# Graph network layer pair: message rows scattered each to its own place by source bucket and summed in a stage of their own

## The chip, the cores and the metric

One core of one Trainium2 chip runs the kernel. The time is the device time of one execution in microseconds. The engines named below are TensorE (PE in the profile; its weight loads are PEld), VectorE (DVE), ScalarE (ACT), GpSimd (POOL) and SyncE (SP). [...]

## The reference

A graph has 6250 nodes with 160 features (64 scalars and 32 vectors of 3) and 206250 edges, sorted by destination. Every node has an edge to itself, and each drawn pair stands in both directions. Two layers run one after the other. The first (`L0_gnn`) gathers the features of an edge's source, multiplies them with weights made from 64 edge scalars and the 4 edge attributes, and sums over the edges of each destination. The second multiplies transformed features with the edge attributes and sums the messages again, this time into the row that the kernel calls the source:

```python
# second layer, per edge e: attributes e0 (1) and e1 (3), transformed node rows
m = combination of five 160-wide rows of the edge's node, weighted by (e0, e1, 1)
agg = segment_sum(m, node, n)           # 6250 x 160
out = x + update(node features, agg)    # products of all pairs of channels
```

So the second edge stage makes one row of 160 numbers for each of the 206250 edges, and has to add those rows up by an index in which the edges are not sorted.

## The kernel before

The program is a row of stages, each a block of five engine programs with a barrier behind it: `input_nodes`, `windows` (checks that the destinations of 512 edges lie close together, result in `BAD`), `messages_by_window` (first edge stage), `middle_nodes`, `second_by_window` (second edge stage), `sources_transposed` and `update_nodes`. `general_edges` is a slow path behind each edge stage that runs only if `BAD` is above 0; otherwise each engine reads `BAD` and skips it.

Edges are padded to 202 halves of 1024 (`HALVES`), or 404 groups of 512, or 1616 tiles of 128. The loops of the edge stages run 101 times (`EIT`) over two halves (`k`) of two groups (`g`) each; `q` counts groups.

In the second edge stage a group goes this way:

- SP loads the Y rows of the window, and for a whole half the relative destinations, the attributes and the source numbers, each broadcast over the partitions (`rel`, `attr`, `srow`), and the sources by lane (`src`).
- VectorE makes `OH`, the weighted one-hot of 512 edges (L1166), and `SAME`, which marks for each pair of edges of a tile whether they have the same source (L1172).
- TensorE makes the messages, four products of 160 columns (L1137). ScalarE copies them to `MS` (L1115). TensorE multiplies `SAME` with `MS` (L1147), so that each edge of a tile holds the sum over all edges of the tile with its source, together with 8 columns from which the first of them can be found.
- ScalarE copies these sums to `SUM` (L1124), one of a ring of four. It waits until the scatters of four groups ago have landed.
- VectorE works out the target rows (L1179 to L1187): the first edge of each source gets the source's row, the others a spare row.
- GpSimd issues four scatters (L1095), 128 rows of 160 numbers each, which the DMA engines add to rows of HBM. Additions into one table may not overlap, so there are six tables (`TABLES`), each with its own semaphore, and each scatter waits for the last one into its table.

The kept lines of that scatter:

```python
pool.wait_ge(table_added, count - 16)
settle(pool, turns)
nc.gpsimd.indirect_dma_start(
    scratch["R"], bass.IndirectOffsetOnAxis(ap=rows[:, 2 * k + g, t:t + 1], axis=0), SUM[:, 2 * k + g, t, 0:D], None,
    compute_op=ALU.add).then_inc(table_added, 16)
```

The six tables are cleared in pieces during the first edge stage: SP issues one of 100 clears (L458) behind the loads of each turn. In the first edge stage GpSimd issues four gathers a group (L506), TensorE, VectorE and ScalarE make messages and sums (L585, L96, L598, L534), and ScalarE stores a window of 32 rows a group (L541), which the next group's sum carries on. `sources_transposed` then loads the six tables, seven tiles of 128 nodes at a time (L1225), adds them on VectorE (L1249 to L1256), turns each tile on TensorE (L1267, L1268) and stores it for the update. Nodes lie in memory as `(p t)`: partition p holds 49 rows that follow one another.

Of the kernel before, what the change touches and what calls it, by code (L numbers as in the profile page):

```python
# [4 lines left out]
FP32 = mybir.dt.float32  # L5
# [5 lines left out]
P = 128  # L11
# [7 lines left out]
TABLES = 6  # L19
CLEAR = 3  # L20
# [139 lines left out]
def input_nodes(nc, io, scratch, SC):  # L160


    with ExitStack() as ctx:
# [23 lines left out]
        h0_rows = scratch["H0"][0:NPAD, :].rearrange("(p t) d -> p t d", t=TILES)  # L187
# [3 lines left out]
        def _(sp):  # L191
            x = io["x"].rearrange("(p t) d -> p t d", t=TILES)
            sp.dma_start(X[:, 0:NSUB, :], x[:, 0:NSUB, :]).then_inc(x0_in, 16)
            sp.dma_start(X[:, NSUB:TILES, :], x[:, NSUB:TILES, :]).then_inc(x_in, 16)
            sp.dma_start(a[:, :], io["node_attr"].rearrange("(p t) o -> p (t o)", t=TILES)).then_inc(a_in, 16)
# [146 lines left out]
def windows(nc, io, scratch, BAD, rel, delta, attr):  # L342
# [3 lines left out]
    with ExitStack() as ctx:  # L346
# [3 lines left out]
        base = sb("w_base", [P, GROUPS], I32)  # L350
        low = sb("w_low", [P, GROUPS, GT])
# [8 lines left out]
        loaded, stored, attr_in = sem("w_loaded"), sem("w_stored"), sem("w_attr_in")  # L360
        chain, first_set = sem("w_chain"), sem("w_first_set")
# [17 lines left out]
        def _(dve):  # L379
# [32 lines left out]
def messages_by_window(nc, io, scratch, BAD, rel, delta, attr):  # L412
# [3 lines left out]
    with ExitStack() as ctx:  # L416
# [38 lines left out]
        def _(sp):  # L455
            def clear(i):

                sp.dma_start(r_parts[bass.ds(i, 1), :, :].rearrange("o p d -> (o p) d"), zero[:, :]).then_inc(cleared, 16)  # L458
# [207 lines left out]
def middle_nodes(nc, io, scratch, SC, RES):  # L666
# [4 lines left out]
    with ExitStack() as ctx:  # L671
# [36 lines left out]
        t_rows = scratch["T"][0:NPAD, :].rearrange("(p t) d -> p t d", t=TILES)  # L708
        y_rows = scratch["Y"][0:NPAD, :].rearrange("(p t) d -> p t d", t=TILES)
# [12 lines left out]
        def _(sp):  # L722
# [9 lines left out]
            sp.dma_start(a[:, :], io["node_attr"].rearrange("(p t) o -> p (t o)", t=TILES)).then_inc(a_in, 16)  # L732
# [29 lines left out]
            sp.dma_start(RES[:, :, :], io["x"].rearrange("(p t) d -> p t d", t=TILES)).then_inc(x_in, 16)  # L762
# [226 lines left out]
def second_by_window(nc, io, scratch, BAD):  # L989


    MW = D + 8
    with ExitStack() as ctx:
# [4 lines left out]
        src = sb("e2_src", [P, 2, HT], I32)  # L998
        srow = sb("e2_srow", [P, 2, HT, P], I32)
# [4 lines left out]
        SAME = sb("e2_same", [P, 2, GT, P])  # L1004
        MS = sb("e2_ms", [P, 2, GT, MW])
        SUM = sb("e2_sum", [P, RING, GT, MW])
        cand = sb("e2_cand", [P, RING, GT, 8])
        first = sb("e2_first", [P, RING, GT])
        gap = sb("e2_gap", [P, RING, GT])
# [3 lines left out]
        spares = sb("e2_spares", [P, RING * GT])  # L1013
        mark = sb("e2_mark", [P, 8])
        limit = sb("e2_limit", [P, 8])
        pM = [ctx.enter_context(nc.psum_tensor(f"e2_pM{k}", [P, 2, 512], FP32)) for k in range(2)]
        pE = [ctx.enter_context(nc.psum_tensor(f"e2_pE{k}", [P, 2, 512], FP32)) for k in range(2)]
        pairs = lambda bank, width: bank[:, :, 0:2 * width].rearrange("p b (t d) -> p b t d", t=2)
        c_in, bases_in, spare_set, attr_zeroed, marked = (
            sem("e2_c_in"), sem("e2_bases_in"), sem("e2_spare_set"), sem("e2_attr_zeroed"), sem("e2_marked"))  # L1020
        src_in, srow_in, rel_in, attr_in, yw_in = (sems(f"e2_{n}_in", 2) for n in ("src", "srow", "rel", "attr", "yw"))
        oh_ready, same_ready = sem("e2_oh_ready"), sem("e2_same_ready")
        m_done, ms_ready, e_done = sem("e2_m_done"), sem("e2_ms_ready"), sem("e2_e_done")
        gap_ready, sum_ready, chain, rows_ready, turns = sem("e2_gap_ready"), sem("e2_sum_ready"), sem("e2_chain"), sem("e2_rows_ready"), sem("e2_turns")
        added = [pool_dma_sem(nc, f"e2_added{k}") for k in range(TABLES)]

        def added_by(i, m):


            table = m % 5 if m < 15 else 5  # L1030
            return added[table], 16 * (3 * i + m // 5 + 1) if m < 15 else 16 * (i + 1)

# [7 lines left out]
        def groups(eng, each, late=None, lag=1):  # L1040

            def body(i):
                for j in range(4):
                    q = 4 * i + j
                    each(q, i, j // 2, j % 2)
                    if late and not (isinstance(q, int) and q < lag):
                        late(q - lag, i if j >= lag else i - 1, (j - lag) % 4 // 2, (j - lag) % 2)

            iterate(eng, EIT, body)
            for q in range(GROUPS - lag, GROUPS) if late else ():  # L1050
                late(q, EIT - 1, q % 4 // 2, q % 2)
# [783 lines left out]
```

## Time and profile before

| | |
|---|---|
| median of 3 runs | 6628.08 us (6605.56 to 6639.46) |
| profiled execution, its own time | 6659.06 us |
| span of its trace | 6657.3 us |
| PE busy | 4353.9 us, 65% |
| DVE busy | 3353.0 us, 50% |
| ACT busy | 981.8 us, 15% |
| POOL busy | 4545.1 us, 68% |
| moved by DMA | 1063 MB, mean 160 GB/s |

The time of an execution is that of its span and a microsecond or two around it. Busy shares are averages over stages with different limits; the DMA-issuing time of GpSimd's indirect transfers counts as busy, that of the hardware queues does not. The granted clock is given as a share of 2.4 GHz, so 0.50 is 1.2 GHz.

### The profile page before, as it was taken

Reading aid. Unit: us, or ns where it says so; the run is one execution under the profiler, and the core shown is the slowest. Engines: PE = TensorE matmul, PEld = TensorE weight load, DVE = VectorE, ACT = ScalarE, POOL = GpSimd, SP = SyncE. Lnnn points to the kernel's source line nnn. Section 1 sums busy time; section 2 is a strip of 40 time slices with the busy share of each in tenths; the row PEclk is TensorE's granted clock in tenths of the full one; section 3 lists DMA queues with packets and bytes.
Section 4 is the critical chain, followed back from the end, with each engine's and each line's share of the span. In section 5 each row is a group of like instructions: output and inputs, shape, how many; then the busy total and the mean of one; then the engine's idle time right before and its main releaser. Section 6 shows DMA issues by size and latency. Waiting matters only on the chain. (4 is left out here: it accounts for less than half of the span.)

```text
span 6657.3 us, 100545 instructions
## 1 busy us (share of the span) xinstructions
PE 4353.9 (65%) x27162; PEld 2873.5 (43%) x27162; DVE 3353.0 (50%) x9626; ACT 981.8 (15%) x2167; POOL 4545.1 (68%) x3379
## 2 busy tenths in 40 slices
PE   6477888888778787555555555555555455269898
PEld 3244444444444365444544444444544444123232
DVE  5577677677677644322222222222222222269998
ACT  1011111111111143111111111111111111100000
POOL 0477777777777600888888888888888888454443
PEclk9999999898999855777776767676677666589999
DMA  4344444444444344878787778777777777688886
GB/s 178 80 117 121 116 117 117 117 117 117 117 119 117 104 147 142 171 156 160 155 162 155 157 153 157 158 158 157 157 158 158 155 157 152 177 296 303 297 300 236
DMA packets 695405, 1063.21 MB, mean 160 GB/s; under 512 B 143400, under 2 KB 500346, under 8 KB 692844
## 3 DMA queue, kind: packets, MB, share of 16 engines
q1 hardware_dynamic: 327204, 743.58, 35.5%
q0 software_dynamic: 313808, 281.85, 28.0%
q10 hardware_dynamic: 54338, 37.12, 1.8%
q8 instruction: 26, 0.43, 0.0%
q14 instruction: 29, 0.24, 0.0%
HBM read 818.30 MB, written 243.88 MB: 160 GB/s over the span
## 5 line engine op out<-in xcount | busy, mean ns | idle before, releaser
L1095 POOL DMA_INDIRECT r_tables<-e_sum,e_rows x1616 | 2553.7, 1580 | 543.2 <-issue 359.1
L506 POOL DMA_INDIRECT e_g<-h_table,e_src x1616 | 1589.0, 983 | 497.4 <-issue 476.3
L1137 PE MATMUL e_pM<-e_yw,e_oh 128*128 128x160 f32 x3232 | 887.1, 446 | 1489.1 <-DVE e_oh L1166 1487.4
L1137 PEld LDWEIGHTS e_pM<-e_yw,e_oh 128*128 128x128 f32 x3232 | 757.2, 297 | 1593.0 <-DVE e_oh L1166 1496.6
L96 DVE TENSOR_TENSOR e_pr<-e_pW,e_g 128x128 f32<-128x128 f32 (+1 forms) x4848 | 1054.2, 293 | 587.8 <-PE e_pW L585 393.3
L1179 DVE TENSOR_TENSOR e_cand<-e_sum,e_limit 128x32 f32<-128x32 f32 x404 | 78.1, 193 | 2010.4 <-ACT e_sum L1124 2010.3
L1147 PE MATMUL e_pE<-e_ms,e_same 128*128 128x168 f32 x3232 | 778.5, 405 | 3.4 <-ACT e_ms L1115 3.4
L585 PE MATMUL e_pW<-e_fc,e_hid 128*128 128x448 f32 x1616 | 763.5, 600 | 0.0
L1147 PEld LDWEIGHTS e_pE<-e_ms,e_same 128*128 128x128 f32 x3232 | 742.3, 277 | 3.7 <-ACT e_ms L1115 3.7
L1389 POOL TENSOR_TENSOR u_z<-u_rep,u_a 128x1344 f32<-128x1344 f32 x112 | 378.9, 3384 | 502.6 <-PE u_pU L1486 279.7
L1124 ACT ACTIVATE e_sum<-e_pE 128x672 f32<-128x672 f32 x404 | 295.0, 730 | 2428.6 <-DMA r_tables<-e_sum,e_rows 2425.1
L576 PE MATMUL e_pH<-e_es,e_fc 128*128 128x512 f32 x404 | 282.7, 788 | 443.6 <-DMA e_es<-in_es 441.3
L598 PE MATMUL e_pS<-e_pr,e_st 128*32 128x160 f32 x12928 | 537.5, 308 | 4.7 <-DVE e_pr L96 4.7
L598 PEld LDWEIGHTS e_pS<-e_pr,e_st 128*32 128x32 f32 x12928 | 384.3, 112 | 320.2 <-issue 223.6
L585 PEld LDWEIGHTS e_pW<-e_fc,e_hid 128*128 128x128 f32 x1616 | 335.2, 214 | 312.9 <-issue 287.3
L1483 PE MATMUL u_pU<-u_z,u_w 128*64 128x448 f32 x1568 | 365.5, 552 | 56.6 <-DVE u_zc L1417 54.3
L1411 DVE TENSOR_TENSOR u_z<-u_rep,u_a 128x1792 f32<-128x1792 f32 x112 | 368.4, 3289 | 37.2 <-DMA u_rep<-a_table 21.8
L1166 DVE SCALAR_TENSOR_TENSOR e_oh<-e_rel,e_node,e_attr 128x512 f32<-128x512 f32 x404 | 302.8, 750 | 94.8 <-issue 44.5
L534 ACT ACTIVATE e_w<-e_pS 128x160 f32<-128x160 f32 x404 | 122.5, 303 | 1303.3 <-DMA t_table<-e_w 906.1
L1172 DVE TENSOR_TENSOR e_same<-e_srow,e_src 128x512 f32<-128x512 int32 x404 | 276.9, 686 | 43.4 <-PE e_pE L1147 42.4
L1115 ACT ACTIVATE e_ms<-e_pM 128x640 f32<-128x640 f32 x404 | 282.5, 699 | 104.0 <-PE e_pM L1137 103.6
L576 PEld LDWEIGHTS e_pH<-e_es,e_fc 128*128 128x128 f32 x404 | 72.0, 222 | 485.0 <-issue 477.5
(164 smaller groups left out, 3718.4 us busy)
## 6 DMA issues: line engine op xcount, KB each, us to landing
e_rel<-rel_row SPq DMA_DIRECT2D x202, 512.0 KB, 4.5
e_srow<-in_src_row SPq DMA_DIRECT2D x202, 512.0 KB, 10.6
e_attr<-in_attr_row SPq DMA_DIRECT2D x202, 500.0 KB
u_rep<-x_table SPq DMA_DIRECT2D x112, 672.0 KB
u_rep<-a_table SPq DMA_DIRECT2D x112, 672.0 KB
e_es<-in_es SPq DMA_DIRECT2D x202, 256.0 KB
u_rep<-x_table SPq DMA_DIRECT2D x112, 448.0 KB
t_table<-e_w ACTq DMA_DIRECT2D x404, 80.0 KB
```

The lines of the kernel that those rows point to most:

```text
L96: mult = lambda o, a, b: nc.vector.tensor_tensor(o, a, b, ALU.mult)
L506: nc.gpsimd.indirect_dma_start(G[:, 2 * k + g, t, :], None, scratch["H0"], bass.IndirectOffsetOnAxis(ap=src[:, k, tile:tile + 1], axis=0)) ...
L576: nc.tensor.matmul(pH[:, :], fc1[:, :], es[:, k, :], start=True, stop=True).then_inc(hid_done, 1)
L585: nc.tensor.matmul(pW[pair][:, :], hid[:, k, P * pair:P * pair + P], fc2[:, :], start=True, stop=True).then_inc(w_done, 1)
L598: last = nc.tensor.matmul(pS[g][WIN * c:WIN * c + WIN, :], ST[:, k, GT * g + t, c, :], taken(pr, c), start=(t == 0), stop=False, skip_grou ...
L1095: nc.gpsimd.indirect_dma_start(scratch["R"], bass.IndirectOffsetOnAxis(ap=rows[:, 2 * k + g, t:t + 1], axis=0), SUM[:, 2 * k + g, t, 0:D], ...
L1137: last = nc.tensor.matmul(pM[g][:, t // 2, D * (t % 2):D * (t % 2) + D], OH[:, g, P * t:P * t + P], YW[:, k, g, :], start=True, stop=True)
L1147: last = nc.tensor.matmul(pE[g][:, t // 2, MW * (t % 2):MW * (t % 2) + MW], SAME[:, g, t, :], MS[:, g, t, :], start=True, stop=True)
L1166: nc.vector.scalar_tensor_tensor(OH[:, g, :], rel[:, k, g, :], node[:, :], attr[:, k, g, :], ALU.is_equal, ALU.mult).then_inc(oh_ready, 1)
L1389: nc.gpsimd.tensor_tensor(Z1[:, n % 2, :, :], REP[:, n % RING, 0:3, :], A1[:, hb, :, :], ALU.mult).then_inc(z1_ready, 1)
L1411: nc.vector.tensor_tensor(Z0[:, k, :, :].rearrange("p (j v) n -> p j v n", j=2), rep[:, 6:8, :].unsqueeze(2).to_broadcast([P, 2, 2, B]), A ...
L1483: nc.tensor.matmul(pU0[half, :], w, z, start=(j < 2), stop=(j >= 7 * QS - 2), skip_group_check=True)
```

## The change

The second edge stage no longer adds rows in HBM. Each message row gets a place of its own in a table `M` of 100 buckets of 2432 rows (`CAPACITY`), a bucket for each 64 nodes. The row's last column, the 161st, holds the node's number within the bucket (`lane`). The place is found on the chip: VectorE compares the four tiles' bucket numbers with 0 to 99 (`BIN`), sums them up along the tiles (`AHEAD`), TensorE multiplies the last sum with a triangular matrix and with ones (rank among the partitions, and the group's total), and VectorE adds a running `COUNT`, picks the edge's own column and forms the row number. Rows beyond a bucket's capacity would go to spare rows and set `BAD`. `SAME`, the second set of products, `SUM`, the six tables and their semaphores go; the scatter has no `compute_op`, and reads `MS` itself, now a ring of four.

A new stage `sums_transposed` loads `M` two buckets at a time, makes one-hots of the 161st column, adds the rows up with products that accumulate over 19 steps, turns and stores each tile. `sources_transposed` becomes a part of the general path, skipped like it. The clears of the first edge stage now clear `M`. `windows` works out `bucket`, `slot` and `lane` of every edge once. Nodes lie as `(t p)` everywhere: tile t holds 128 nodes that follow one another.

```diff
-TABLES = 6
-CLEAR = 3
+BUCKETS = 100
+HALF = P // 2
+CAPACITY = 19 * P
+MW = D + 1
...
-        h0_rows = scratch["H0"][0:NPAD, :].rearrange("(p t) d -> p t d", t=TILES)
+        h0_rows = scratch["H0"][0:NPAD, :].rearrange("(t p) d -> p t d", p=P)
...
-            x = io["x"].rearrange("(p t) d -> p t d", t=TILES)
+            x = io["x"].rearrange("(t p) d -> p t d", p=P)
...
+            sp.dma_start(src[:, :], io["src_lane"]).then_inc(src_in, 16)
...
+            nc.vector.tensor_scalar(number[:, :], src[:, :], 6, None, ALU.logical_shift_right).then_inc(split, 1)
+            nc.vector.tensor_scalar(within[:, :], src[:, :], HALF - 1, None, ALU.bitwise_and).then_inc(split, 1)
...
+            nc.vector.tensor_copy(bucket[:, :], number[:, :])
+            nc.vector.tensor_copy(lane[:, :], within[:, :])
+            nc.vector.tensor_scalar(slot[:, :], number[:, :], float(CAPACITY), spare[:, :], ALU.mult, ALU.subtract)
...
-        zero = sb("e1_zero", [P, CLEAR * D])
+        zero = sb("e1_zero", [P, CAPACITY // P * MW])
-        r_parts = scratch["R"].rearrange("(b p q) d -> b p (q d)", p=P, q=CLEAR)
+        m_parts = scratch["M"][0:BUCKETS * CAPACITY, :].rearrange("(b p q) d -> b p (q d)", p=P, q=CAPACITY // P)
...
@@ second_by_window, SP @@
-                wait_from(sp, same_ready, 2 * h - 2)
-                sp.dma_start(src[:, k, :], ...)
-                sp.dma_start(srow[:, k, :, :].rearrange("p t e -> p (t e)"), ...)
@@ second_by_window, GpSimd @@
+            def scatter(q, i, k, g):
+                j = 2 * k + g
+                pool.wait_ge(ms_ready, q + 1)
                 pool.wait_ge(rows_ready, q + 1)
                 settle(pool, turns)
                 for t in range(GT):
-                    pool.wait_ge(table_added, count - 16)
-                    settle(pool, turns)
+                    nc.gpsimd.indirect_dma_start(
+                        scratch["M"], bass.IndirectOffsetOnAxis(ap=rows[:, j, t:t + 1], axis=0), MS[:, j, t, :], None).then_inc(sent[j], 16)
@@ second_by_window, ScalarE @@
+                wait_from(act, sent[j], 16 * GT * i)
+                nc.scalar.activation(MS[:, j, :, 0:D].rearrange("p (b t) d -> p b t d", b=2), pairs(pM[g], D), ACT.Copy)
+                nc.scalar.activation(MS[:, j, :, D:MW], lane[:, bass.ds(GT * q, GT)].unsqueeze(2), ACT.Copy).then_inc(ms_ready, 1)
@@ second_by_window, TensorE @@
+                nc.tensor.matmul(pR[g][:, 0, :], below[:, :], AHEAD[:, g, GT, :], start=True, stop=True)
+                nc.tensor.matmul(pR[g][:, 1, :], ones[:, :], AHEAD[:, g, GT, :], start=True, stop=True).then_inc(r_done, 1)
@@ second_by_window, VectorE: counts, then the one-hot, then places of the group before @@
+                nc.vector.tensor_tensor(BIN[:, g, :, :], bins[:, :].unsqueeze(1).to_broadcast([P, GT, BUCKETS]),
+                                        bucket[:, bass.ds(GT * q, GT)].unsqueeze(2).to_broadcast([P, GT, BUCKETS]),
+                                        ALU.is_equal).then_inc(bin_ready, 1)
+                for t in range(GT):
+                    if t:
+                        dve.wait_ge(ahead_ready, GT * q + t)
+                    nc.vector.tensor_tensor(AHEAD[:, g, t + 1, :], AHEAD[:, g, t, :], BIN[:, g, t, :], ALU.add).then_inc(ahead_ready, 1)
...
+                dve.wait_ge(r_done, q + 1)
+                nc.vector.tensor_tensor(START[:, :], COUNT[:, :], pR[g][:, 0, :], ALU.add).then_inc(start_ready, 1)
+                nc.vector.tensor_tensor(COUNT[:, :], COUNT[:, :], pR[g][:, 1, :], ALU.add).then_inc(count_ready, 1)
+                nc.vector.tensor_tensor(RANK[:, :, :], AHEAD[:, g, 0:GT, :], START[:, :].unsqueeze(1).to_broadcast([P, GT, BUCKETS]),
+                                        ALU.add).then_inc(chain, 1)
+                nc.vector.tensor_tensor(HIT[:, :, :], RANK[:, :, :], BIN[:, g, :, :], ALU.mult).then_inc(chain, 1)
+                nc.vector.tensor_reduce(rank[:, :], HIT[:, :, :], AX.X, ALU.add).then_inc(chain, 1)
+                nc.vector.tensor_tensor(place[:, :], rank[:, :], slot[:, bass.ds(GT * q, GT)], ALU.add).then_inc(chain, 1)
+                nc.vector.scalar_tensor_tensor(place[:, :], rank[:, :], float(CAPACITY), place[:, :], ALU.is_lt,
+                                               ALU.mult).then_inc(chain, 1)
+                wait_from(dve, sent[j], 16 * GT * i)
+                nc.vector.tensor_scalar(rows[:, j, :], place[:, :], spare[:, :], None, ALU.add).then_inc(rows_ready, 1)
@@ sums_transposed, new: SP, VectorE, TensorE @@
+            for n in range(TILES):
+                if n >= SLOTS:                       # SLOTS = 3, RUN = 19
+                    sp.wait_ge(s_done, n - SLOTS + 1)
+                for b in range(2):
+                    sp.dma_start(MB[:, n % SLOTS, b, :, :].rearrange("p q d -> p (q d)"),
+                                 runs[2 * n + b:2 * n + b + 1, :, :].rearrange("o p d -> (o p) d")).then_inc(m_in[n % SLOTS][b], 16)
...
+                    nc.vector.tensor_tensor(OH[:, n % 2, b, :, :], MB[:, n % SLOTS, b, :, D:MW].to_broadcast([P, RUN, HALF]),
+                                            lanes[:, :].unsqueeze(1).to_broadcast([P, RUN, HALF]), ALU.is_equal).then_inc(oh_ready, 1)
...
+                for q in range(RUN):
+                    for b in range(2):
+                        last = nc.tensor.matmul(pS[n % 2][HALF * b:HALF * b + HALF, :], OH[:, n % 2, b, q, :],
+                                                MB[:, n % SLOTS, b, q, 0:D], start=(q == 0), stop=(q == RUN - 1), skip_group_check=True)
```

In `sums_transposed` ScalarE copies each tile's sum to SBUF, TensorE turns the tile before (two transposes), and ScalarE copies the turned halves and stores seven tiles at a time.

## Rows read from the trace of the kernel before

**Rows 1.** The page: the span in 40 equal slices.

```profile
POOL 0477777777777600888888888888888888454443
PEclk9999999898999855777776767676677666589999
```

**Rows 2.** Windows: four stretches; busy us (instructions) by engine, PEclk, DMA share, GB/s.

```profile
200.00:2350.00 2150.00, 1677.02 (x15783) 904.91 (x15784) 1476.10 (x5689) 251.33 (x636) 1595.88 (x1624) 0.91 0.44 116
2350.00:2660.00 310.00, 258.86 (x866) 192.07 (x867) 145.96 (x469) 126.36 (x491) 1.93 (x2) 0.50 0.41 142
2666.00:5743.00 3077.00, 1566.48 (x6429) 1463.38 (x6427) 873.20 (x2815) 543.36 (x805) 2553.75 (x1616) 0.70 0.79 155
...
5900.00:6657.00 757.00, 693.90 (x3604) 225.51 (x3600) 687.41 (x376) 13.60 (x28) 364.03 (x109) 0.99 0.85 290
```

**Rows 3.** Waits of the second edge stage, 2666 to 5743 us.

```profile
ACT e_sum L1124 <- DMA r_tables<-e_sum,e_rows: 2425.1, 399, 12.2
```

**Rows 4.** The accumulating scatter, by its tile: duration ns min/median/max, first and last start.

```profile
L1095 POOL DMA_INDIRECT r_tables<-e_sum,e_rows x1616: 1532/1540/2075, 2666.5 to 5737.3; - x180
```

**Rows 5.** The gather of the first edge stage, by its tile.

```profile
L506 POOL DMA_INDIRECT e_g<-h_table,e_src x1616: 949/953/2002, 229.2 to 2309.5; - x180
```

**Rows 6.** Order of time, second edge stage, one scatter; idle before in brackets.

```profile
3180.44 1.54 POOL L1095 DMA_INDIRECT r_tables<-e_sum,e_rows  x1 [0.30 <-issue]
```

**Rows 7.** Order of time, first edge stage, one gather.

```profile
1201.48 0.95 POOL L506 DMA_INDIRECT e_g<-h_table,e_src  x1 [0.30 <-issue]
```

**Rows 8.** DMA by queue, 1000 us of the first edge stage, and its gathers.

```profile
q0 software_dynamic: 37260, 63.67, 28.3%
...
e_g<-h_table,e_src POOLq DMA_INDIRECT x777
```

**Rows 9.** DMA by queue, 1000 us of the second edge stage, and its scatters.

```profile
q0 software_dynamic: 75609, 43.05, 40.6%
q1 hardware_dynamic: 55985, 113.86, 38.8%
...
r_tables<-e_sum,e_rows POOLq DMA_INDIRECT x527, 6.2
```

**Rows 10.** Groups by shape, VectorE, whole run: busy, mean ns.

```profile
L96 DVE TENSOR_TENSOR e_pr<-e_pW,e_g 128x128 f32<-128x128 f32 x2424 | 617.1, 282 | 587.8 <-PE e_pW L585 393.3 <-DMA e_g<-h_table,e_src 187.9
...
L1166 DVE SCALAR_TENSOR_TENSOR e_oh<-e_rel,e_node,e_attr 128x512 f32<-128x512 f32 x404 | 302.8, 750 | 94.8 <-issue 44.5 <-DMA e_srow<-in_src_row 36.9 <-PE e_pM L1137 3.4
...
L96 DVE TENSOR_TENSOR e_pr<-e_pW,e_g 128x64 f32<-128x64 f32 x808 | 172.8, 214 | 0.0
...
L1170 DVE TENSOR_SCALAR e_gap<-e_src,e_spare 128x4 f32<-128x4 int32 x404 | 94.2, 233 | 0.0
...
L1187 DVE TENSOR_TENSOR e_rows<-e_gap,e_spares 128x4 int32<-128x4 f32 x404 | 66.4, 164 | 13.9
...
L393 DVE TENSOR_REDUCE w_rising<-w_up 128x1 f32<-128x404 f32 x1 | 0.6, 575 | 0.0
L389 DVE TENSOR_TENSOR delta_kept<-w_base 128x403 f32<-128x403 int32 x1 | 0.6, 574 | 0.0
```

**Rows 11.** DMA of the sums' loads, 5744 to 5800 us, 40 slices.

```profile
GB/s 0 0 6 0 6 67 246 413 422 426 426 410 410 410 410 413 416 403 51 0 0 78 210 211 323 410 422 429 412 270 364 417 424 422 419 419 400 115 6 0
```

**Rows 12.** Order of time, first edge stage: 16 windowed matmuls at either clock.

```profile
1210.14 1.29 PE L598 MATMUL e_pS<-e_pr,e_st 128*32 128x160 f32 x32
...
2314.22 2.46 PE L598 MATMUL e_pS<-e_pr,e_st 128*32 128x160 f32 x32 [2.72 <-DVE e_pr L96]
```

**Rows 13.** Order of time, end of the first edge stage: two stores of its carry.

```profile
2305.53 1.04 ACTq L541 DMA_DIRECT2D t_table<-e_w  x1
...
2309.31 1.07 ACTq L541 DMA_DIRECT2D t_table<-e_w  x1
```

**Rows 14.** Order of time, first loads of the sums' stage and of the update.

```profile
5751.10 6.15 SPq L1225 DMA_DIRECT2D n_rk<-r_tables  x12
...
5856.13 0.36 SPq L1327 DMA_DIRECT2D u_w<-in_wu  x1
```

More of the change, by code:

```diff
@@ L1003, in second_by_window @@
         OH = sb("e2_oh", [P, 2, GT * P])
[L1004 to L1009, printed above, removed]
+        MS = sb("e2_ms", [P, RING, GT, MW])
+        BIN = sb("e2_bin", [P, 2, GT, BUCKETS])
+        AHEAD = sb("e2_ahead", [P, 2, GT + 1, BUCKETS])
+        START = sb("e2_start", [P, BUCKETS])
+        COUNT = sb("e2_count", [P, BUCKETS])
+        RANK = sb("e2_rank", [P, GT, BUCKETS])
+        HIT = sb("e2_hit", [P, GT, BUCKETS])
+        rank = sb("e2_rank_of", [P, GT])
+        place = sb("e2_place", [P, GT])
         rows = sb("e2_rows", [P, RING, GT], I32)
@@ L1024, in second_by_window @@
[L1024 to L1031, printed above, removed]
+        c_in, bases_in, spare_set, bins_set, attr_zeroed = (
+            sem("e2_c_in"), sem("e2_bases_in"), sem("e2_spare_set"), sem("e2_bins_set"), sem("e2_attr_zeroed"))
@@ L1033, in second_by_window @@
+        most_ready, bad_set = sem("e2_most_ready"), sem("e2_bad_set")
+        sent = [pool_dma_sem(nc, f"e2_sent{k}") for k in range(RING)]
         y_lanes = scratch["Y"].rearrange("n (c d) -> (n c) d", c=5)
@@ L1038, in fast, with groups @@
                 run()
-        def groups(eng, each, late=None, lag=1):
+        def groups(eng, each, late=None):
             def body(i):
@@ L1139, in messages, with both @@
                 last.then_inc(m_done, 1)
-            def sums(q, i, k, g):
-                pe.wait_ge(ms_ready, q + 1)
-                pe.wait_ge(same_ready, q + 1)
-                wait_from(pe, sum_ready, q - 1)
-                for t in range(GT):
-                    last = nc.tensor.matmul(pE[g][:, t // 2, MW * (t % 2):MW * (t % 2) + MW], SAME[:, g, t, :], MS[:, g, t, :],
-                                            start=True, stop=True)
-                last.then_inc(e_done, 1)
+            def both(q, i, k, g):
+                ranks(q, i, k, g)
+                messages(q, i, k, g)
             def run():
-                pe.wait_ge(marked, 1)
-                groups(pe, messages, sums)
+                pe.wait_ge(c_in, 32)
+                pe.wait_ge(ones_set, 1)
+                groups(pe, both)
             fast(pe, run)
@@ new lines, in run @@
+            def run():
+                nc.vector.memset(ones[:, :], 1.0).then_inc(ones_set, 1)
+                nc.vector.memset(AHEAD[:, :, 0, :], 0.0).then_inc(zeros_set, 1)
+                nc.vector.memset(COUNT[:, :], 0.0).then_inc(zeros_set, 1)
+                dve.wait_ge(zeros_set, 2)
+                dve.wait_ge(c_in, 32)
+                dve.wait_ge(spare_set, 1)
+                dve.wait_ge(bins_set, 1)
+                groups(dve, both, places)
+                dve.wait_ge(count_ready, GROUPS)
+                nc.vector.tensor_reduce(most[:, :], COUNT[0:1, :], AX.X, ALU.max).then_inc(most_ready, 1)
+                dve.wait_ge(most_ready, 1)
+                nc.vector.tensor_scalar(BAD[:, :], most[:, :], float(CAPACITY), None, ALU.is_gt).then_inc(bad_set, 1)
+                dve.wait_ge(bad_set, 1)
@@ L1583, in run @@
             def run():
+                if second:
+                    sp.wait_ge(zeroed, 1)
+                    for k in range(5):
+                        sp.dma_start(table.rearrange("(b p q) d -> b p (q d)", b=5, p=P)[k:k + 1, :, :].rearrange("o p d -> (o p) d"),
+                                     zero[:, :]).then_inc(cleared, 16)
+                    sp.wait_ge(cleared, 16 * 5)
                 sp.dma_start(mark[:, :], io["mark"]).then_inc(c_in, 16)
@@ L1737, in build @@
         BAD = keep.enter_context(nc.sbuf_tensor("bad_kept", [1, 1], I32))
+        bucket, slot, lane = (keep.enter_context(nc.sbuf_tensor(f"{n}_kept", [P, GROUPS * GT], FP32)) for n in ("bucket", "slot", "lane"))
         SC = until_middle.enter_context(nc.sbuf_tensor("sc_kept", [P, TILES, 192], FP32))
```

324 lines of the change are left out of this document (184 added, 140 removed).

## Prediction

> **What bounds the kernel now.** I read the forty slices first [rows 1]: GpSimd is busy at 7 to 8 tenths through two long stretches, the two edge stages, with a short gap between them and the node update at the end. The windows [rows 2] give the lengths: first edge stage about 2150 us, middle 310, second edge stage 3077, update 757. The second edge stage is 46% of the span, and all of this change but its preparation is there or just behind it. In it VectorE is busy 873 us of 3077, TensorE 1566, ScalarE 543, GpSimd 2554. The waits [rows 3] name the scatters' landings, 2425 us in front of ScalarE; that reads like a latency problem, but ScalarE is not the bound: it waits for a buffer whose scatter GpSimd has not yet issued. The scatter's tile [rows 4] shows 1616 scatters, median 1540 ns each; order of time [rows 6] shows a 0.30 us pause in front of each. Four per group make 4 x 1.84 = 7.36 us. Measured is (5737.3 - 2666.5)/403 = 7.62 us a group, so 97% of the pace is GpSimd issuing scatters. The first edge stage is the same picture with gathers: 0.95 us [rows 5] and the same 0.30 us pause [rows 7], (2309.5 - 229.2)/1615 = 1.29 us each, 5.15 us a group.
>
> **Second edge stage: GpSimd.** The scatter keeps its count and loses its addition and the waits on earlier scatters into one table. A plain scatter is nowhere in the trace. The nearest rows are the gather (plain, indexed on one side, 0.95 us) and the accumulating scatter (same direction, 1.54 us). The queues give the reason to lean: a gather costs the DMA engines 0.283 x 16 x 1000/777 = 5.8 engine-us, an accumulating scatter 0.406 x 16 x 1000/527 = 12.3 [rows 8, 9], and 75609/527 = 143 packets against 37260/777 = 48. The addition is a different and larger list of work per row, and GpSimd writes that list. I take the gather's 0.95 us, 5.15 us a group with its usual losses, and keep 1.54 us (7.5 us a group) as the other end.
>
> **Second edge stage: VectorE.** It did about 2.2 us of work a group (873/404) and gets a new program. From shapes [rows 10]: bin comparison 128x400 0.57; four sums 128x100, between 0.214 (64 wide) and 0.282 (128), so 0.25 each, 1.01; the one-hot, unchanged, 0.75; START and COUNT 0.25 each, 0.50; RANK 0.57; HIT 0.57; the reduction of 400 0.575; then 0.16, about 0.20 (between 0.164 and 0.233) and 0.23 for place and rows. Sum 5.15 us. Ten of these wait for the one before; such a step costs 13.9/404 = 0.034 us [rows 10], 0.34 in all: 5.5 us at most. Independent neighbours overlap a little, which I bound by zero loss: 5.15. VectorE and GpSimd are then level and tied by buffers four groups deep. I take 5.35 us for the pair, bounds 5.15 and 5.6. The new work would be hidden if scatters stayed at 7.36; at 0.95 nothing covers it.
>
> **Second edge stage: the rest.** TensorE swaps four 168-column products for two of 100; it averaged 3.9 us a group, so it stays under the pace. ScalarE loses the 672-wide copy and gains one of four columns. SP loses the broadcast of source rows and the small source load, and its wait on SAME. The hardware queue took 0.388 x 16 x 1000/131.75 = 47 engine-us a group [rows 9]; without a third of its broadcasts about 33. With four scatters at 5.8 to 12.3 that is 56 to 82 engine-us, 3.5 to 5.1 us on 16 engines: covered, narrowly at the dear end. Saved: 403 x (7.62 - 5.35) = 915 us.
>
> **The sums.** Before, first load of that stage to first load of the update is 5856.1 - 5751.1 = 105 us [rows 14]. Now each of 49 tiles loads two buckets of 128 x 19 x 161 x 4 bytes, 3.13 MB, 153 MB in all against 24. The old loads with long runs ran at 410 to 426 GB/s [rows 11]: at 420, 7.46 us a tile, 366 us. VectorE's two comparisons of 1216 elements: the slope between 64 and 403 wide is 1.06 ns an element, 1.44 us each, 2.9 a tile, covered. TensorE: 38 products of 160 columns on 64 columns of the array. In the first edge stage 16 products of 160 columns on 32 took 1.29 us with four side by side at 2.4 GHz, 2.46 at 1.2 GHz [rows 12], so 0.32 and 0.62 a wave; two side by side make 19 waves, 6.1 or 11.7 us a tile, plus some 0.6 or 0.9 for the transposes. At 2.4 GHz that fits under the loads. I take it, with 27 us to fill and drain: 393 us, so +288. What decides is the clock; see the rivals.
>
> The DMA page of the Trainium skill (DMA: Bandwidth & Descriptors, Specifications) limits a core to about 358 GB/s from HBM. Here the rows show 410 to 426, so they disagree; by the page the loads would take 428 us instead of 366, and the time would be some 60 us more.
>
> **Preparation.** The six tables' clearing (24.6 MB) becomes M's (157 MB), 1.57 MB for 0.25 behind each pair of halves in the first edge stage. At 420 GB/s that is 3.7 us of all engines in 20.6. The stage's engines are 44% busy [rows 2], and GpSimd has gathers four groups ahead. The tightest chain is the carry's store on ScalarE's queue: 9.31 - 5.53 = 3.78 us a group at its fastest [rows 13] against 5.15, a slack of 5.5 us per four groups, more than one burst. I take +20, bounds 0 and 370 (each burst in full). In the windows stage five VectorE passes over 1616 elements at up to 1.9 us (same slope), partly under the attribute load: +6. The node input comes as 6272 rows of 640 bytes instead of long runs: at the gather's 45 ns a row (5.8/128) 18 us on 16 engines for 10 before, of which little is covered at the start: +8. Middle stage and output store keep row sizes or hide the shorter ones: 0 to 5, taken as 0. From the last scatter (5737.3, 1.5 long, landing 6.1) to the next stage's load is 6 us [rows 4, 9, 14], with a skipped general stage in it; one more skipped stage and one more hand-over: +8. Together +42.
>
> **Sum.** 6657 - 915 + 288 + 42 = 6072 us for the profiled execution. That one took 6659 us where the median of the runs is 6628; 30 less gives 6045.
>
> **Rivals.**
> - *The scatter's issue does not get cheaper* (slower). For: the 1.54 us may belong to writing rows to HBM, which the gather never does; nothing in this trace separates direction from addition. Against: the packets and engine time above. Place: GpSimd, 4 x 1.84 = 7.36, 7.5 us a group; saved only 403 x 0.12 = 48 us, and the sums still cost 330 with preparation: 6657 - 48 + 330 - 30 = 6910 us. It decides once a plain scatter's issue is over 1.37 us (7.62 - 330/403 = 6.80 us a group, less the stage's losses of 0.14 and the pauses of 1.20). The same skill page (Anatomy of one DMA) puts most of a DMA's fixed cost in the write receipt, heaviest at HBM, and little in making descriptors; by that dropping the addition would leave the cost where it is.
> - *It lands in between*, say 1.25 us: 6.3 us a group, +390: 6430 us.
> - *TensorE stays at 1.2 GHz in the sums.* For: it is at 0.50 when it arrives, and the middle stage kept 0.50 for 310 us at 259/310 = 84% busy. Against: the update reached 0.99 at 92% busy, and the first edge stage 0.91 at 78% [rows 2]; a slow TensorE here would be busy without a break. 12.6 us a tile, 49 x 5.1 = +250: 6295 us.
> - *The clears slow the gathers or stores* in the first edge stage, every burst in full: +350, 6395 us.
> - That the general path is taken can be left out: a bucket holds 206250/97.7 = 2112 rows on average and has 2432 places, seven times the square root of the mean away.
>
> **Chances.** Forecast 0.55 (its own range 5960 to 6160: pitch 5.15 to 5.6 is -80 to +100, loads at 380 GB/s +40). Cold sums 0.13. In between 0.10. Clears 0.07. Dear scatter 0.15. The range reaches over all but the last and the far ends: 5950 to 6450. Half a per cent, 33 us, is about what a measurement of this kernel can tell from no change; only a scatter near the turning point falls there, 0.01. Slower is the first rival and a combination of dear clears with a cold clock, 0.16; faster 0.83.
>
> **What the profile after would show.** Plain scatters at 0.95 us (right) or 1.5 (wrong); groups 5.2 to 5.6 us apart with VectorE over nine tenths busy and few idle stretches; the sums' loads over 400 GB/s with TensorE at 2.4 GHz and its products about 0.16 us apart; the first edge stage still at 5.15 us a group. A ScalarE or VectorE wait on the scatters' landing as long as before, with a short issue, would mean that the DMA engines bound it. The forecast fails by the scatter's issue time first, the clock in the sums second.

## The result and the profile after

The changed kernel takes 6045.7 us (median of 4 runs, 6025.8 to 6079.7) against 6624.3 for the kernel before: ratio 0.913, 95% interval 0.909 to 0.918, 579 us faster. The profiled execution has a span of 6048.8 us against 6657.3, so the traces have 608.5 us to account for. Both numbers are of one trace each. In the traces the DMAs are issued by SyncE, ScalarE and GpSimd alone.

The page's forty slices, the counterpart of [rows 1], with VectorE's and the DMA engines' lines:

```profile
DVE  6367767777677774568888888888888833389998
...
POOL 0377777777777772037777777777777700164443
PEclk9999999999999996555556655656555599899999
DMA  4365565555555554355555555555555599898886
```

In VectorE's second edge stage the digit has gone from 2 (873 of 3077 us in [rows 2]) to 8, GpSimd is at 7 where it was at 8, and a stretch of two to three slices at PEclk 9 and DMA 9 has appeared behind it: the sums. The windows of the first edge stage, of the second and of the sums, columns as in [rows 2]:

```profile
239.00:2306.00 2067.00, 1648.32 (x15684) 878.99 (x15685) 1451.89 (x5638) 243.52 (x604) 1574.98 (x1616) 0.94 0.59 182
2650.00:4840.00 2190.00, 1288.40 (x4824) 1110.49 (x4824) 1917.38 (x5635) 322.08 (x806) 1648.02 (x1616) 0.58 0.57 170
4847.00:5240.00 393.00, 294.57 (x3822) 268.27 (x3822) 139.68 (x98) 35.99 (x147) 0.56 (x3) 0.95 0.97 402
```

From marks that both traces have, before against after: first gather 229.2 to 239.2 (+10); the gathers, first to last, 2080.3 to 2066.4 (-14); last gather to first scatter 357.0 to 344.1 (-13); the scatters, first to last, 3070.8 to 2188.6 (-882); last scatter to the sums' first load 13.8 to 8.6 (-5); from there to the update's first load 105.0 to 397.7 (+293); the update 801.2 to 804.2 (+3). Sum -608. The second edge stage gave 882 us and the sums took a third of it back.

The scatter by its tile, to set beside [rows 4] and [rows 5]:

```profile
L1098 POOL DMA_INDIRECT m_table<-e_ms,e_rows x1616: 954/961/1459, 2649.7 to 4838.3; - x180
```

Its median is 961 ns: the gather's, not the accumulating scatter's 1540. The groups of the second edge stage by shape (busy us, mean ns, idle in front of them):

```profile
L1098 POOL DMA_INDIRECT m_table<-e_ms,e_rows x1616 | 1648.3, 1020 | 559.5 <-issue 541.0 <-DVE e_rows L1203 18.2 <-DMA m_table<-e_ms,e_rows 0.3
...
L1167 DVE TENSOR_TENSOR e_ahead<-e_ahead,e_bin 128x100 f32<-128x100 f32 x1612 | 423.3, 263 | 64.4
L1174 DVE SCALAR_TENSOR_TENSOR e_oh<-e_rel,e_node,e_attr 128x512 f32<-128x512 f32 x404 | 302.0, 748 | 55.5 <-DMA e_attr<-in_attr_row 54.3
...
L1192 DVE TENSOR_TENSOR e_hit<-e_rank,e_bin 128x400 f32<-128x400 f32 x404 | 232.4, 575 | 13.8
L1158 DVE TENSOR_TENSOR e_bin<-e_bins,bucket_kept 128x400 f32<-128x400 f32 x403 | 230.8, 573 | 26.4 <-issue 26.4
L1194 DVE TENSOR_REDUCE e_rank_of<-e_hit 128x4 f32<-128x400 f32 x404 | 230.2, 570 | 13.9
L1189 DVE TENSOR_TENSOR e_rank<-e_ahead,e_start 128x400 f32<-128x400 f32 x404 | 229.2, 567 | 0.0
...
L1187 DVE TENSOR_TENSOR e_count<-e_count,e_pR 128x100 f32<-128x100 f32 x404 | 101.1, 250 | 0.0
L1186 DVE TENSOR_TENSOR e_start<-e_count,e_pR 128x100 f32<-128x100 f32 x404 | 101.1, 250 | 0.0
L1203 DVE TENSOR_SCALAR e_rows<-e_place,e_spare 128x4 int32<-128x4 f32 x404 | 95.1, 235 | 33.8
...
L1196 DVE TENSOR_TENSOR e_place<-e_rank_of,slot_kept 128x4 f32<-128x4 f32 x404 | 66.2, 164 | 51.8 <-DVE e_rank_of L1194 0.2
L1198 DVE SCALAR_TENSOR_TENSOR e_place<-e_rank_of,e_place 128x4 f32<-128x4 f32 x404 | 65.5, 162 | 13.7
```

The means of VectorE's rows, with 0.263 four times, add up to 5.15 us a group. VectorE's busy time is 1917.4/404 = 4.75 us a group: neighbours that do not wait for each other overlap by 0.40. The idle column tells the rest. VectorE is busy 1917 of 2190 us; in front of its dependent steps it stands 64.4 + 13.8 + 13.9 + 33.8 + 51.8 + 13.7 = 191 us, in front of the one-hot 55 (a load of `attr`) and in front of the bins 26. These fill the window. GpSimd's mean is 1020 ns where its median is 961, and 559.5/1616 = 0.35 us lie before each scatter where the bare pause is 0.30. A group takes 2188.6/403 = 5.43 us. GpSimd is nearly as full as VectorE: without the 18.2 us before its first scatter, its pauses are (559.5 - 18.2)/404 = 1.34 us a group, 0.14 more than four bare ones. Which of the two sets the pace, this trace alone does not tell; the experiments do.

DMA by queue in 1000 us of the same stage, for [rows 9]:

```profile
q1 hardware_dynamic: 51819, 110.89, 39.8%
q0 software_dynamic: 35511, 61.04, 17.4%
```

1000/1.355 = 738 scatters fall in that stretch, so one costs 0.174 x 16 x 1000/738 = 3.8 engine-us (time on one of the 16 DMA engines), less than a gather's 5.8 and a third of the accumulating one's 12.3. It is 35511/738 = 48 packets, as many as a gather's.

In the sums, what all queues moved in 40 slices of 4860 to 5200 us, and then two tiles in order of time:

```profile
GB/s 424 425 423 425 419 427 423 424 424 425 422 424 423 419 428 423 425 422 426 421 421 429 420 427 422 414 414 427 396 417 427 423 425 417 428 422 417 428 423 421
```

```profile
5218.28 5.40 PE L1291 MATMUL n_pS<-n_mb,n_oh 128*64 128x160 f32 x76 [1.59 <-DVE n_oh L1272]
5220.55 1.43 DVE L1272 TENSOR_TENSOR n_oh<-n_mb,n_lanes 128x1216 f32<-128x1216 f32 x1 [2.33 <-DMA n_mb<-m_table]
...
5224.15 1.43 DVE L1272 TENSOR_TENSOR n_oh<-n_mb,n_lanes 128x1216 f32<-128x1216 f32 x1 [2.17 <-DMA n_mb<-m_table]
...
5225.63 5.40 PE L1291 MATMUL n_pS<-n_mb,n_oh 128*64 128x160 f32 x76 [1.60 <-DVE n_oh L1272]
```

The queues move 422 GB/s without a break; 139.7 of the 143.6 MB are the queue of the loads, 411 GB/s, and most of the rest are ScalarE's stores of turned tiles. This tile takes 5225.63 - 5218.28 = 7.35 us: TensorE needs 5.40 of it for 38 products at 2.4 GHz and waits the rest for the second bucket's one-hot, which starts when its load has landed. It is a short one. From the first tile's comparison (4853.25) to the last one's (5220.55) 48 tiles take 7.65 us each; most take 7.3 to 7.5, some 7.7 to 8.8.

### The profile page after: what moved, and what is told of

The parts are those of the page before. It is cut to its first block and busy times, and to the rows that moved or that the text cites. A ratio compares the mean times of both kernels' runs of the same rounds, so it can differ in the third digit from the quotient of the medians.

```text
span 6048.8 us, 108132 instructions
## 1 busy us (share of the span) xinstructions
PE 4314.7 (71%) x29270; PEld 2751.1 (45%) x29270; DVE 4492.4 (74%) x12526; ACT 774.3 (13%) x2216; POOL 3623.4 (60%) x3384
## 5 line engine op out<-in xcount | busy, mean ns | idle before, releaser
L1098 POOL DMA_INDIRECT m_table<-e_ms,e_rows x1616 | 1648.3, 1020 | 559.5 <-issue 541.0
L1140 PE MATMUL e_pM<-e_yw,e_oh 128*128 128x160 f32 x3232 | 920.8, 462 | 34.3 <-issue 24.6
L1131 PE MATMUL e_pR<-e_ahead,e_below 128*128 128x100 f32 x808 | 277.1, 442 | 876.8 <-DVE e_ahead L1167 876.8
L1140 PEld LDWEIGHTS e_pM<-e_yw,e_oh 128*128 128x128 f32 x3232 | 808.1, 315 | 56.2 <-issue 48.3
L1131 PEld LDWEIGHTS e_pR<-e_ahead,e_below 128*128 128x128 f32 x808 | 184.5, 284 | 1034.1 <-DVE e_ahead L1167 729.4
L592 PE MATMUL e_pH<-e_es,e_fc 128*128 128x512 f32 x404 | 264.4, 741 | 343.1 <-DMA e_es<-in_es 339.4
L1167 DVE TENSOR_TENSOR e_ahead<-e_ahead,e_bin 128x100 f32<-128x100 f32 x1616 | 424.3, 263 | 64.5
L1291 PE MATMUL n_pS<-n_mb,n_oh 128*64 128x160 f32 x3724 | 277.4, 309 | 109.2 <-DVE n_oh L1272 109.2
L1272 DVE TENSOR_TENSOR n_oh<-n_mb,n_lanes 128x1216 f32<-128x1216 f32 x98 | 139.7, 1425 | 254.7 <-DMA n_mb<-m_table 254.7
L1291 PEld LDWEIGHTS n_pS<-n_mb,n_oh 128*64 128x64 f32 x3724 | 260.6, 141 | 124.6 <-DVE n_oh L1272 91.5
```

The source lines that it names most:

```text
L1098: nc.gpsimd.indirect_dma_start(scratch["M"], bass.IndirectOffsetOnAxis(ap=rows[:, j, t:t + 1], axis=0), MS[:, j, t, :], None).then_inc(sen ...
L1131: nc.tensor.matmul(pR[g][:, 0, :], below[:, :], AHEAD[:, g, GT, :], start=True, stop=True)
L1140: last = nc.tensor.matmul(pM[g][:, t // 2, D * (t % 2):D * (t % 2) + D], OH[:, g, P * t:P * t + P], YW[:, k, g, :], start=True, stop=True)
L1167: nc.vector.tensor_tensor(AHEAD[:, g, t + 1, :], AHEAD[:, g, t, :], BIN[:, g, t, :], ALU.add).then_inc(ahead_ready, 1)
L1291: last = nc.tensor.matmul(pS[n % 2][HALF * b:HALF * b + HALF, :], OH[:, n % 2, b, q, :], MB[:, n % SLOTS, b, q, 0:D], start=(q == 0), stop ...
```

## Experiments

Four kernels ran beside each other and beside the kernel before (6647.9 us there, 7 runs), four more in a second series (6645.8 us over all 11 runs). Ratios are to the kernel before of the same series; the changed kernel's own is 0.913. The kernel before was some 20 us faster beside the changed kernel (6624.3) than in either series, so that differences of times to the changed kernel's 6045.7 and differences by the ratios are not quite the same. Stage paces are (last start - first start)/403 of the scatters.

**The addition put back** (`x_add`).

```diff
-  scratch["M"], ...(ap=rows[:, j, t:t + 1], axis=0), MS[:, j, t, :], None).then_inc(sent[j], 16)
+  scratch["M"], ...(ap=rows[:, j, t:t + 1], axis=0), MS[:, j, t, :], None,
+      compute_op=ALU.add).then_inc(sent[j], 16)
```

> The changed kernel with one thing put back: the scatter adds into M (cleared before, so nothing else changes). If the addition is what made a scatter's issue 1.54 us, its median goes from 0.96 to about 1.54 us, a group from 5.42 to about 7.5 us, and the time rises by 404 x 2.1 = 840 us to some 6890 us, slower than the kernel before. If the issue time came from the waits on the six tables, the duplicate spare rows or the source tile of the kernel before, it stays near 0.96 us and the time near 6045.

Measured 6930.5 us (2 runs), ratio 1.042 (1.037 to 1.047). Its scatter by tile:

```profile
L1098 POOL DMA_INDIRECT m_table<-e_ms,e_rows x1616: 1533/1541/2023, 2687.4 to 5722.1; - x180
```

One argument moves the issue from 961 to 1541 ns with the same direction, tables, rows and waits, and the pace from 5.43 to 7.53 us. The addition, not the write to HBM, was what GpSimd paid for. The DMA engines pay too: 0.468 x 16 x 1000/532 = 14.1 engine-us and 144 packets a scatter in 1000 us of this stage. The run also shows what the rest of the change is worth with the addition kept: the kernel would be 280 us slower than before.

**The kernel before without the addition** (`b_plain`); most of the sums are missing from its output.

```diff
-  ..., SUM[:, 2 * k + g, t, 0:D], None,
-      compute_op=ALU.add).then_inc(table_added, 16)
+  ..., SUM[:, 2 * k + g, t, 0:D], None).then_inc(table_added, 16)
```

> The kernel before with its scatters writing in place of adding; it leaves the summing in HBM out, so its output lacks most of the sums. Nothing else changes: SAME, six tables, their waits. If the addition is all that GpSimd was slow with, a scatter issues in 0.95 us, a group takes 5.0 to 5.3 us (each table's wait, five scatters back, is 6.3 us long and covers a landing of 3.3 to 6.1), and the time falls by 403 x 2.35 = 950 to about 5680 us. If the landing waits take over as the bound, a group stays above 6 us and the time above 6000.

Measured 5839.9 us, ratio 0.879 (0.876 to 0.883). Scatter by tile, then the wait that VectorE's one-hot has now (total us, times, longest):

```profile
L1095 POOL DMA_INDIRECT r_tables<-e_sum,e_rows x1616: 955/962/1510, 2649.9 to 4885.6; - x180
```

```profile
DVE e_oh L1165 <- DMA e_srow<-in_src_row: 940.6, 192, 11.0
```

The same 962 ns without any of the new structure. The pace is 2235.7/403 = 5.55 us, not the 5.0 to 5.3 expected, and the time 160 us above the 5680. Two new waits stand there. VectorE waits 941 us for the broadcast of the source rows, a load that the change drops. And GpSimd's own pauses name the landing of earlier scatters into the same table:

```profile
L1095 POOL DMA_INDIRECT r_tables<-e_sum,e_rows x1616 | 1614.9, 999 | 647.6 <-issue 394.6 <-DMA r_tables<-e_sum,e_rows 205.8 <-DVE e_rows L1186 34.9
```

The 205.8 us are 354 pauses, some 100 us more than as many bare ones of 0.30, or 0.25 us a group. No run separates the two.

**VectorE loaded with idle work** (`x_dve4`).

```diff
             onehots(q, i, k, g)
+            for e in extra:                      # four tiles of [P, 100]
+                nc.vector.tensor_tensor(e[:, :], bins[:, :], bins[:, :], ALU.add)
```

> The changed kernel with four more independent 128x100 operations of VectorE a group in the second edge stage, some 0.17 to 0.25 us each, 0.7 to 1.0 a group. If VectorE sets the 5.42 us of a group (its program is busy or in a dependent step nearly all the time), a group becomes 6.1 to 6.4 us and the time rises by 280 to 400 us. If GpSimd sets it and VectorE has 0.3 us or more to spare, the time rises by less than 240 us.

Measured 6301.4 us, ratio 0.948 (0.944 to 0.952). The scatters, and the added group over 380 groups:

```profile
L1099 POOL DMA_INDIRECT m_table<-e_ms,e_rows x1616: 954/983/1418, 2649.8 to 5092.2; - x180
```

```profile
L1182 DVE TENSOR_TENSOR e_extra<-e_bins 128x100 f32<-128x100 f32 x1519 | 293.9, 253 | 0.0
```

Added busy time is 293.9/380 = 0.77 us a group; the pace rose from 5.43 to 2442.4/403 = 6.06, by 0.63. The missing 0.14 is the wait for `attr` (55 us, 0.14 a group), which is gone from the waits: the load now has the time. On GpSimd's side the pauses grew by (770.6 - 559.5)/404 = 0.52 us a group and the issue by 4 x 0.028 = 0.11, so most of the 0.63 is waiting and not a slower GpSimd. The whole time alone would not decide it: 256 us more (230 by the ratios) lies between the 280 of the first expectation and the 240 of the second. The pace followed VectorE's work, so VectorE set it in the changed kernel, with that load a little late behind it and GpSimd 0.14 us a group behind.

**Ranks on TensorE** (`x_pe`). BIN becomes two bytes wide and TensorE makes the rank within the group from it; START and the four sums go.

```diff
-  nc.tensor.matmul(pR[g][:, 0, :], below[:, :], AHEAD[:, g, GT, :], start=True, stop=True)
-  nc.tensor.matmul(pR[g][:, 1, :], ones[:, :], AHEAD[:, g, GT, :], start=True, stop=True).then_inc(r_done, 1)
+  nc.tensor.matmul(pR[g][:, 0, 0:400], below16[:, :], BIN of 4 tiles, start=True, stop=False, ...)
+  for s in range(1, GT):
+      nc.tensor.matmul(pR[g][:, 0, 100 * s:400], ones[:, :], BIN of the first 4 - s tiles, start=False, ...)
+  for t in range(GT):
+      last = nc.tensor.matmul(pR[g][:, 1, 0:100], ones[:, :], BIN[:, g, t, :], start=(t == 0), stop=(t == GT - 1))
...
-  AHEAD[t + 1] = AHEAD[t] + BIN[t], four times; START = COUNT + pR[0]; RANK = AHEAD + START
+  RANK = pR[0] + COUNT
```

> The changed kernel with the ranks made on TensorE from one-hots of two bytes: the four sums along the tiles and START leave VectorE, TensorE gets eight products for two, and COUNT is added in a gap. VectorE's program falls from 5.15 to about 3.9 us a group. If VectorE is the bound and GpSimd issues as in the first edge stage, a group falls to 5.1 us and the time by 403 x 0.3 = 120 to about 5925 us. If the scatters' own issue (mean 1.02 us and 0.335 between) is the bound, whatever VectorE does, it stays at 5.4 and the time within 30 us of 6045.

Measured 5964.5 us, ratio 0.898 (0.894 to 0.901). The scatters, GpSimd's group, and a wait that VectorE did not have before:

```profile
L1098 POOL DMA_INDIRECT m_table<-e_ms,e_rows x1616: 956/961/1461, 2613.0 to 4726.2; - x180
```

```profile
L1098 POOL DMA_INDIRECT m_table<-e_ms,e_rows x1616 | 1618.1, 1001 | 513.4 <-issue 469.9 <-DVE e_rows L1202 24.3 <-ACT e_ms L1121 18.9
```

```profile
DVE e_rows L1202 <- DMA m_table<-e_ms,e_rows: 299.5, 116, 6.3
```

The pace is 2113.2/403 = 5.24 us; 4 x (1618.1 + 513.4)/1616 = 5.28 of GpSimd's own issuing and pauses fill it, and VectorE now waits for scatters to land before it may reuse `rows`. The bound has moved to GpSimd. The gain in this stage is 75 us, less than the 120 expected, since the issue did not drop to the first edge stage's mean (1001 ns for 975). The whole time fell by 81 us (some 100 by the ratios).

**The same with VectorE loaded** (`x_pe4`): the four idle operations of `x_dve4` in `x_pe`.

> The kernel with its ranks on TensorE, plus the same four idle 128x100 operations of VectorE a group that cost the changed kernel 0.63 us a group (6.05 for 5.42). If moving the ranks made GpSimd the bound at 5.23 us, VectorE has about 1.0 us a group to spare there (3.9 and its dependent steps against 5.2) and the added 0.77 us cost nothing: within 40 us of 5965. If VectorE still sets the pace, or slows GpSimd's issue in proportion to its own work, a group gets 0.3 to 0.7 us longer and the time rises by 120 to 280 us.

Measured 6012.1 us, ratio 0.904 (0.901 to 0.907); GpSimd's group:

```profile
L1099 POOL DMA_INDIRECT m_table<-e_ms,e_rows x1616 | 1658.0, 1026 | 529.4 <-issue 505.2 <-DVE e_rows L1205 19.6 <-ACT e_ms L1122 4.3
```

The pace is 2167.8/403 = 5.38, 0.14 more for 0.77 of added work, and the time 48 us more, for the 40 or less and the 120 or more expected. It is neither of the two expectations in full: VectorE no longer sets the pace, but the mean issue of a scatter went from 1001 to 1026 ns, four of them 0.10 us, and the pauses before them by 0.04. The medians are 961 and 960, so some scatters take longer and the rest are untouched.

**Every clear twice** (`x_clear2`).

```diff
   sp.dma_start(m_parts[bass.ds(i, 1), :, :]..., zero[:, :]).then_inc(cleared, 16)
+  sp.dma_start(n_parts[bass.ds(i, 1), :, :]..., zero[:, :]).then_inc(cleared, 16)   # a table nobody reads
```

> The changed kernel with every clear in the first edge stage done twice, the second into a table that nothing reads: 3.13 MB behind each pair of halves for 1.57. In the changed kernel the stage took 2066 us against 2080 before, so one clear was hidden. If bursts are absorbed up to the carry store's slack of 5.5 us per four groups, two of 3.7 us exceed it by some 2 us: 100 x 2 = +200 us. If a burst is absorbed by sharing (the engines are 59% busy with one clear, some 75% with two), the stage stays within 30 us.

Measured 6418.9 us, ratio 0.966 (0.962 to 0.969). The first edge stage went from 2066 to 2418 us, 3.5 us a turn of four groups, more than the 2 expected. Order of time shows the carry's stores on ScalarE's queue, first in the changed kernel behind one clear (issued at 1203.79), then here behind two (1216.25 and 1216.73):

```profile
1204.77 1.05 ACTq L557 DMA_DIRECT2D t_table<-e_w  x1
...
1212.81 1.04 ACTq L557 DMA_DIRECT2D t_table<-e_w  x1
...
1216.90 1.04 ACTq L557 DMA_DIRECT2D t_table<-e_w  x1
...
1221.14 1.04 ACTq L557 DMA_DIRECT2D t_table<-e_w  x1
...
1225.24 1.05 ACTq L557 DMA_DIRECT2D t_table<-e_w  x1
```

```profile
1220.49 1.04 ACTq L559 DMA_DIRECT2D t_table<-e_w  x1
...
1230.05 1.04 ACTq L559 DMA_DIRECT2D t_table<-e_w  x1
...
1234.30 1.05 ACTq L559 DMA_DIRECT2D t_table<-e_w  x1
```

Behind one clear a step takes 8.04 us, behind two 9.56, and the steps that follow 3.7 to 4.3. But the large clear is not what makes a long step. The kernel before, whose clear has a sixth of the size, has one in most turns as well: from 400 to 1400 us 41 steps are over 6.2 us, 8.0 on average, and in the changed kernel 42, 7.7 on average. One from the trace of the kernel before:

```profile
1201.61 1.04 ACTq L541 DMA_DIRECT2D t_table<-e_w  x1
...
1208.82 0.30 ACT L534 ACTIVATE e_w<-e_pS 128x160 f32<-128x160 f32 x1 [4.23 <-PE e_pS L606]
...
1209.81 1.04 ACTq L541 DMA_DIRECT2D t_table<-e_w  x1
```

There ScalarE waits for TensorE, so the chain of stores has slack. In front of ScalarE's copy of the window, over the whole stage, the waits are (total us, times, longest; before, changed kernel, `x_clear2`):

```profile
ACT e_w L534 <- DMA t_table<-e_w: 902.6, 281, 5.7
...
ACT e_w L534 <- PE e_pS L606: 387.5, 120, 4.7
```

```profile
ACT e_w L550 <- DMA t_table<-e_w: 1255.0, 373, 9.3
```

```profile
ACT e_w L552 <- DMA t_table<-e_w: 1716.6, 396, 12.5
```

The waits for TensorE are 387.5 us before, 95.4 in the changed kernel and 4.5 here. Taken as the slack, over a hundred turns, the large clear used 2.9 of 3.9 us a turn, and the stage kept its length: four steps from 1204.77 to 1225.24 take 20.47 us, as long as GpSimd's sixteen gathers, 16 x 2066.4/1615. Two clears use it up and lengthen the turn. More than one step of a turn is then stretched: the clears' own step takes 1220.49 - 1215.27 = 5.22 us, before the 9.56.

**Smaller buckets** (`x_cap18`): `CAPACITY = 18 * P` for `19 * P`.

> The changed kernel with 18 x 128 places a bucket for 19 x 128 (the fullest bucket of these inputs holds 2235 rows). If the sums are bound by their loads (422 GB/s, 7.4 us a tile, VectorE and TensorE waiting), a tile loses a nineteenth: 49 x 0.39 = 19 us, to about 6027 us. If TensorE's products (5.4 of 7.4 us, after the comparison of 1.4) set the pace it loses about as much, 49 x 0.28 = 14; with neither, for a fixed cost per load, nothing.

Measured 6030.7 us, ratio 0.907 (0.905 to 0.910). From the first product's start to the last one's, the sums take 5212.2 - 4859.4 = 352.8 us for 5230.7 - 4858.4 = 372.3: 19.5 less. That is the 19 expected of the loads and more than the 14 of the products. The whole kernel's gain is not clear of the runs' scatter; the stage's stands in one trace of each kernel.

**Ranks on TensorE and smaller buckets** (`x_pe18`).

> Ranks on TensorE and 18 x 128 places together: 81 and 19 us are in different stages and should add up, to about 5945 us; if the shorter clears or buckets matter elsewhere, more.

Measured 5931.6 us (6 runs, 5894.3 to 5952.5), ratio 0.893 (0.891 to 0.896), 114 us under the changed kernel's median (133 by the ratios), for the 5945 expected: the two gains add up within the runs' scatter. It is faster than both kernels. Inputs that overfill a bucket of 2304 rows would go to the general path, which no run took.

## Why the prediction came out

The mechanism is the forecast one: a plain scatter issues like a gather, VectorE and GpSimd then stand level, and the sums give a third back. That the total came within a microsecond is luck. For the traced execution the forecast was 6072, and its span is 6048.8: the second edge stage gave 33 us less, the sums took 5 more, the rest took 61 less than booked. From 6072 to the median 30 us were to come off (that is 6042; the 6045 has 27), and the measured median lies only 3 below the span. The two errors, 23 and 24, met.

- *GpSimd in the second edge stage.* The scatter's issue was taken as the gather's 0.95 us; it is 0.961 in the median. The packets that spoke for it went with it: 48 for a gather and for a plain scatter, 144 with the addition in `x_add`. `x_add` and `b_plain` show the addition as the cause; that GpSimd is slower because it writes a longer list is argued from the packets and not shown. The rival that the issue stays dear, and its price of 6910, is what `x_add` measures: 6930.
- *VectorE in the second edge stage.* Forecast 5.15 us of durations and 5.15 to 5.5 with its dependent steps; measured 5.15, and it is VectorE that sets 5.43. I took 5.35 for the pair. Two sizes were off against each other: dependent steps cost 191/404 = 0.47 us, not 0.34, and overlap gave back 0.40 where I took nothing. `attr`'s load, in no term, costs 0.14. Saved 882 for 915. VectorE is 88% busy, not over nine tenths, because the idle time before its steps is that long.
- *DMA in that stage.* Bounds of 5.8 to 12.3 engine-us for a scatter; measured 3.8. The lower bound was wrong: a gather was no floor for a write. Rows of 644 bytes showed no penalty against `b_plain`'s of 640, where a scatter costs 0.175 x 16 x 1000/728 = 3.8 as well.
- *Sums.* 7.46 us a tile by the loads, measured 7.65 on average; 393 us in all, measured 397.7 with 10 of hand-over to the update (last stores at 5234.6, first load 5244.6) that I had booked under preparation. The difference of 0.2 us a tile fits what the term left out: the sums' own stores, 49 tiles of 82 KB through the same DMA engines, 4.0 MB or 9.5 us at 422 GB/s (an estimate). TensorE's products take 5.40 us a tile for the 6.1 forecast, both hidden. The clock rose in the first tile: granted 0.50 until 4860 us, 0.96 from there to 5200, and 6.72 us for the first tile's products. So the rival of a cold TensorE did not happen, with 295 of 393 us busy at 0.95. `x_cap18` bears out that the loads set the stage. The 358 GB/s for a core's HBM in the Trainium skill's page DMA: Bandwidth & Descriptors (Specifications) does not hold in this trace, at 422 over 340 us (411 for the loads alone).
- *Preparation.* Booked +42, measured within the marks before the sums +10 - 14 - 13 - 5 = -22. The +10 until the first gather is what was booked for node input and windows (14). The clears were booked at 20 and cost nothing that shows. I compared a burst of 3.7 us with 5.5 of slack, which took four groups at their fastest step; the waits for TensorE give 3.9, and one clear used three quarters of it. So the comparison came out right with a slack that was too large. `x_clear2` went beyond it, and there my model was off by 1.5 us a turn. The -14 of the gathers is no effect of the change: their median is 947 in `b_plain`, too, and 955 in `x_add`. The +8 for one more skipped stage and hand-over came out as -5 before the sums and 10 behind them; a plain scatter lands sooner (3.8 us in `x_pe` for 6.1), and no run separates that from the skipped stage.
- *Middle stage to first scatter*, -13, was in no term. Six of it is the fill of the second edge stage: 20.3 us from GpSimd's first instruction to the first scatter for 26.5. The `srow` load is no longer in it; that this is the reason was not tried. The rest is not explained.

What the changed kernel should have done differently is on VectorE, and the forecast's own numbers had it: two engines level at 5.15, with nothing to spare on the one that does the arithmetic. `x_pe` is that kernel.

## What to carry to other kernels

An accumulating indirect scatter costs the engine that issues it, not only the DMA engines: ask what the issue would be without the addition before blaming landings. When one engine's pace falls from 7.6 to about 5 us, list every program that is now over 5 (here VectorE; in `b_plain` a broadcast load or the landing waits), since the next bound stands right there. A large background clear is best checked against the slack of the longest chain of small stores beside it, not against the average DMA load. Read that slack from what the chain waits for besides its own stores, and look for the same long step in the kernel before, before a burst is blamed for it.

## What the runs showed of the hardware

- Issue of a 128-row indirect DMA on GpSimd: 0.96 us plain in either direction, 1.54 us with addition, and 0.30 us before each. Engine time 3.8 (scatter), 5.8 (gather, kernel before), 12.3 (with addition, kernel before) and 14.1 engine-us (with addition, `x_add`).
- Four idle operations of VectorE a group lengthen GpSimd's mean issue: from 1020 to 1048 ns (`x_dve4`, median 961 to 983) and from 1001 to 1026 (`x_pe4`, median unchanged). VectorE's busy share alone does not order them: it is 88% in the changed kernel and 78% in `x_pe4`, which has the longer issue. The cause was not tried.
- The middle stage ran at different granted clocks in different executions of the same code. The stretch from 2340 to 2560 us in the changed kernel and in `x_pe18` (columns as in [rows 2]):

```profile
2340.00:2560.00 220.00, 194.25 (x711) 156.15 (x711) 112.98 (x407) 103.68 (x407) 0.00 (x0) 0.50 0.45 151
```

```profile
2340.00:2560.00 220.00, 189.26 (x845) 143.46 (x844) 139.60 (x455) 124.43 (x484) 0.00 (x0) 0.69 0.51 172
```

At 0.50 and 0.69 (1.2 GHz all the time and some of it at 2.4), the first scatter came at 2649.7 and 2596.0 us. `x_cap18` has 0.62 there and `x_pe` 0.66, `x_pe4` 0.52. So up to 50 us between single traces of such kernels can lie there, and the gains above are read from stage paces and medians. Whether the kernels with their ranks on TensorE ran this stage at the higher clock more often, and owe it a part of their medians, is open.
